# First layer of a four-layer block: mixing products in two PSUM banks, a key part moved, weight loads issued earlier, low parts and one more read on GpSimd

**Profile.** How to read it: one execution, slowest core, us unless ns; L and a number is a source line. 1 busy time by engine, 2 the same in 40 slices (tenths; PEclk the granted TensorE clock), 3 DMA queues, 4 the chain that set the end, 5 groups by cost and what they waited for, 6 DMA issues and landing times.

```text
span 368.9 us, 6846 instructions; the slowest of 8 cores (368.7 to 369.1 us)
## 1 busy us (share of the span) xinstructions
PE 361.5 (98%) x2450; PEld 306.4 (83%) x2450; DVE 205.4 (56%) x539; ACT 196.1 (53%) x479; POOL 148.8 (40%) x178
## 2 busy tenths in 40 slices
PE   8999999999999999999999999999999999999997
PEld 5588898988868887889789999878999998887776
DVE  4589656479826886302345656534665654128930
ACT  3256234468933898251656655442756652527833
POOL 2235233653322662342347756552658745000010
PEclk9999999999999999999999999999999999999999
DMA  6999835711210500039993000075000000000000
GB/s 169 295 307 242 278 87 125 219 36 56 84 59 0 144 4 0 2 112 290 339 324 132 1 3 0 2 206 166 0 3 1 2 0 2 0 0 2 4 2 14
DMA packets 9381, 34.21 MB, mean 93 GB/s; under 512 B 1058, under 2 KB 2180, under 8 KB 7428
## 3 DMA queue, kind: packets, MB, share of 16 engines
q1 hardware_dynamic: 9060, 32.72, 29.4%
q10 hardware_dynamic: 288, 1.05, 1.2%
HBM read 33.64 MB, written 0.13 MB: 92 GB/s over the span
## 4 chain that ended last, share of the span: by engine, by line
PE 85%; DVE 10%; issue 2%; ACT 1%; DMA 1%; SPq 0%; ACTq 0%
PE ps L1650 8%; PE ps L1630 7%; PE ps L403 7%; PE ps L1661 6%; PE ps L1611 5%; PE ps L651 5%; PE ps L1641 4%; PE ps L628 3%; PE ps L380 3%; DVE z_a L1414 3%; PE ps L1186 2%; DVE z_a L1009 2%; PE ps L2051 2%; PE ps L1238 2%; PE ps L1200 2%
## 5 line engine op out<-in xcount | busy, mean ns | idle before, releaser
L1848 POOL TENSOR_TENSOR z_a<-z_a,z_w 128x512 f32<-128x512 f32 x32 | 33.2, 1039 | 45.4 <-DVE z_w L1782 45.4
L1716 ACT ACTIVATE z_a<-ps,z_w 128x257 f32<-128x257 f32 x64 | 29.8, 471 | 18.7 <-DVE z_w L1774 18.7
L1725 ACT ACTIVATE z_a<-ps 128x512 f32<-128x512 f32 x32 | 19.1, 597 | 30.1 <-PE ps L1641 30.1
L1630 PE MATMUL ps<-kv_zone,z_w 128*128 128x257 f32 x128 | 33.2, 382 | 0.2
L607 POOL TENSOR_TENSOR w_lo<-z_s,w_hi 128x512 fp32r<-128x512 f32 x22 | 28.1, 1279 | 13.0 <-ACT w_hi L602 5.3
L1650 PE MATMUL ps<-z_a,kv_zone 128*128 128x256 f32 x128 | 33.0, 380 | 0.0
L1792 DVE TENSOR_SCALAR w_hi<-ps,cols 128x256 fp32r<-128x256 f32 x32 | 15.5, 484 | 27.4 <-PE ps L1650 27.4
L1774 DVE TENSOR_REDUCE z_w<-ps 128x2 f32<-128x514 f32 x32 | 22.2, 693 | 13.5 <-PE ps L1630 13.5
L1323 ACT ACTIVATE z_a<-z_a 128x256 f32<-128x256 f32 x64 | 27.8, 500 | 0.7 <-DVE z_a L1414 0.5
L1630 PEld LDWEIGHTS ps<-kv_zone,z_w 128*128 128x128 f32 x128 | 22.0, 190 | 2.8 <-DVE z_w L1765 1.0
L1405 DVE SCALAR_TENSOR_TENSOR ps<-ps,z_a 128x512 f32<-128x512 f32 x32 | 21.1, 694 | 5.2 <-PE ps L1186 5.2
(11 more groups left out here) (278 smaller groups left out, 919.8 us busy)
## 6 DMA issues: line engine op xcount, KB each, us to landing
z_s<-wkv_dram SPq DMA_DIRECT2D x32, 256.0 KB, 3.8
z_w<-w_dram SPq DMA_DIRECT2D x2, 1024.0 KB, 7.7
z_s<-wq_dram SPq DMA_DIRECT2D x1, 2048.0 KB, 10.5
z_a<-wo_dram SPq DMA_DIRECT2D x1, 2048.0 KB, 17.9
z_a<-wq_dram SPq DMA_DIRECT2D x1, 2048.0 KB, 14.0
z_w<-wo_dram SPq DMA_DIRECT2D x1, 2048.0 KB, 19.6
z_a<-fc_dram SPq DMA_DIRECT2D x2, 1024.0 KB, 23.6
z_s<-l_w_dram SPq DMA_DIRECT2D x2, 1024.0 KB, 12.1
```

The costliest lines, as they stand in the source:

```text
L1630: m = pe.matmul(ps[:, 2 * (h % 2) + q, 0:KEYS], qT[(h // 2) % 2][:, h % 2, q * P:(q + 1) * P], kT[a][:, h, :], start=True, stop=True)
L1716: m = s.activation(pr[h % 2][:, q, :], ps[:, 2 * (h % 2) + q, 0:KEYS], ACT.Exp, bias=small["neg"][h % 2][:, q:q + 1], accum_out=small["sum ...
L1848: g.tensor_tensor(part, part, wide(small["inv"][h % 2], 2, [P, TC, T]), ALU.mult).then_inc(S("l2_norm"), 1)
```

**Timings so far.**

| | before |
|---|---|
| median of 3 runs | 371.51 us |
| time of the profiled execution | 371.15 us |
| its span, slowest core | 369.1 us (368.7 to 369.1 over the cores) |
| granted TensorE clock | 1.0 on all cores |
| TensorE busy, of the span | 361.5 us, 98% |
| VectorE / ScalarE / GpSimd busy | 205.4 / 196.1 / 148.8 us |

**Task.**

```python
xn = ln(x); sx = token_shift(xn) - xn
xxx = tanh((xn + sx * maa_x) @ maa_w1).reshape(b, l, 5, 1, 32)
xxx = matmul(xxx, maa_w2).reshape(b, l, 5, E)        # five mixing products
x5 = xn[:, :, None] + sx[:, :, None] * (maa_stack + xxx)
w = exp(-exp(time_decay + tanh(x5[:, :, 1] @ decay_w1) @ decay_w2))
r, k, v = x5[:, :, 3] @ Wr.T, x5[:, :, 0] @ Wk.T, x5[:, :, 2] @ Wv.T
g = silu(x5[:, :, 4] @ Wg.T)
# per head (32 heads of 8): s_t = k_t v_t^T + w_t * s_(t-1); out_t = r_t (u k_t v_t^T + s_(t-1))
x = x + group_norm(out) * g @ Wo.T
x = x + sigmoid(xr @ ffn_Wr.T) * (square(relu(xk @ ffn_Wk.T)) @ ffn_Wv.T)
# then: self and cross attention + MLP; two cross attentions (16 heads of 128) + MLP; a resampler layer
```

**Patch.** Seven things: (1) the last 32 mixing channels get a bank of their own (`maab`); their two products come after the 128-column ones, one before the first pair of `mix` products and one between the two pairs, and the fifth `mix` product comes after `dec2`; (2) the halves of key part K0 move behind `dec1` and behind the first four spreads, and the banks of K0, the spreads and V0 change with it; (3) ScalarE issues the two loads of `w0` when x has landed, ahead of its wait for `cols`; (4) the third addition of `x5` goes from GpSimd to VectorE; (5) `low_part` 0 and 1 go from VectorE to GpSimd; (6) one `read` goes from VectorE to GpSimd (six to seven); (7) for the second half of the channels the `bonus` term is multiplied first, not last, in the sum.

```diff
@@ -152,10 +152,11 @@
     def pinned(owner, **at):
         return [(name, owner, pin) for name, pin in at.items()]
 
-    p = norm("a", (4, 5)) + pinned("s", maa=0) + [(f"mix{f}", "v", n + 1) for n, f in enumerate(MIX_ORDER[:4])]
-    p += pinned("s", K0=5) + [(f"mix{MIX_ORDER[4]}", "v", 0)] + pinned("s", dec1=1, k=2) + pinned("w", dec2=6) + pinned("s", v=3) + pinned("r", r=7)
-    p += pinned("v", vb0=4, vb1=5, vb2=0, vb3=1, vb4=2) + pinned("s", K1=3) + pinned("v", vb5=4)
-    p += pinned("s", g=5) + pinned("v", bonus=0, vb6=1, vb7=2) + pinned("s", K2=3, V0=4) + pinned("v", y0=5, y1=0, var=6)
+    p = norm("a", (4, 5)) + pinned("s", maa=0) + [(f"mix{f}", "v", n + 1) for n, f in enumerate(MIX_ORDER[:2])]
+    p += pinned("s", maab=6) + [(f"mix{f}", "v", n + 3) for n, f in enumerate(MIX_ORDER[2:4])] + pinned("s", dec1=1, k=2)
+    p += pinned("w", dec2=6) + [(f"mix{MIX_ORDER[4]}", "v", 0)] + pinned("s", v=3) + pinned("r", r=7)
+    p += pinned("v", vb0=4, vb1=1, vb2=0, vb3=2) + pinned("s", K0=5) + pinned("v", vb4=4) + pinned("s", K1=3) + pinned("v", vb5=1)
+    p += pinned("s", g=5) + pinned("v", bonus=0, vb6=2, vb7=4) + pinned("s", K2=3, V0=1) + pinned("v", y0=5, y1=0, var=6)
     p += pinned("s", V1=7, K3=0) + pinned("v", rs=1) + pinned("s", K4=2) + tokens("wo", (3, 4)) + pinned("s", V2=5, K5=6)
     p += norm("f", (7, 0)) + pinned("s", V3=1) + pinned("v", kk=2) + pinned("s", rr=3) + tokens("fv", (4, 5)) + pinned("s", K6=6, V4=7, K7=0)
     p += norm("b", (6, 2)) + fill('b', 3) + tokens("ao", (4, 5), "s") + norm("c", (6, 2)) + tokens("co", (4, 5), "s") + norm("d", (6, 1))
@@ -335,7 +336,7 @@
         def wide(ap, n, shape):
             return ap.unsqueeze(n).broadcast_to(shape)
 
-        POOL_READS = 6
+        POOL_READS = 7
         turns = BankTurns(bank_plan(), ps, S("bank_full"), {"v": S("bank_free_v"), "s": S("bank_free_s"), "w": S("scan"), "r": S("read_v")},
                           {"dec2": EC * S0, "r": EC * S0 // 2 - POOL_READS})
         LN = {n: k for k, n in enumerate("afbcdghi")}
@@ -739,22 +740,30 @@
                 pe.matmul(ps[:, NB - 1, 0:T], ident[:, :], still[:, :], start=True, stop=True)
 
             pe.wait_ge(S("maa_in"), 48)
-            bank = turns.open(pe, "maa")
-            for k in range(EC):
-                pe.wait_ge(S("t1"), k + 1)
-                pe.matmul(bank[:, 0:T], maa_w1[:, k, 0:P], t1[:, k, :], start=(k == 0), stop=(k == EC - 1), skip_group_check=True)
-                m = pe.matmul(bank[0:RANK, T:2 * T], maa_w1[:, k, P:MIX * RANK], t1[:, k, :], start=False, stop=(k == EC - 1),
-                              skip_group_check=True)
-            turns.close(m)
-            pe_part(pe, "K0", (0,))
-            pe.wait_ge(*turns.emptied("maa"))
-            for n, f in enumerate(MIX_ORDER):
-                if n == 4:
-                    pe_part(pe, "K0", (1,))
+            bank, bank_b = turns.open(pe, "maa"), turns.open(pe, "maab")
+
+            def mixing_b(k):
+                m = pe.matmul(bank_b[0:RANK, 0:T], maa_w1[:, k, P:MIX * RANK], t1[:, k, :], start=(k == 0), stop=(k == EC - 1))
+                if k == EC - 1:
+                    turns.close(m)
+
+            def mix(f):
                 w, r = (maa_w2a, RANK * f) if f < 4 else (maa_w2b, 0)
                 src = xx1a if f < 4 else xx1b
                 pe_channels(pe, turns.open(pe, f"mix{f}"), lambda k, e: w[r:r + RANK, e * P:(e + 1) * P],
                             lambda k: src[r:r + RANK, :], kc=1)
+
+            for k in range(EC):
+                pe.wait_ge(S("t1"), k + 1)
+                m = pe.matmul(bank[:, 0:T], maa_w1[:, k, 0:P], t1[:, k, :], start=(k == 0), stop=(k == EC - 1))
+            turns.close(m)
+            mixing_b(0)
+            pe.wait_ge(*turns.emptied("maa"))
+            mix(MIX_ORDER[0])
+            mix(MIX_ORDER[1])
+            mixing_b(1)
+            mix(MIX_ORDER[2])
+            mix(MIX_ORDER[3])
 
             def mix_ready(f):
                 pe.wait_ge(S("x5"), MIX_ORDER.index(f) + 1)
@@ -771,6 +780,7 @@
             for k in range(EC):
                 m = pe.matmul(bank[0:DEC, 0:T], dec_w1[:, k, :], mixed(1)[:, k, :], start=(k == 0), stop=(k == EC - 1))
             turns.close(m)
+            pe_part(pe, "K0", (0,))
             pe.wait_ge(S("w0_in"), 16)
             project("k", 0, W0.index('Wk'))
 
@@ -793,7 +803,8 @@
                     else:
                         pe.wait_ge(S("read_v"), n - POOL_READS + 1)
                     for j in range(2 * i, 2 * i + 2):
-                        pe.matmul(bank[:, 0:T], centre[:, j, :], st[:, e, j, 0:T], start=(j == 0), stop=False)
+                        m = pe.matmul(bank[:, 0:T], centre[:, j, :], st[:, e, j, 0:T], start=(e == 0 and j == 0), stop=(e == 1 and j == S0 - 1))
+                return m
 
             def read_end(e, bank):
                 pe.wait_ge(*turns.emptied("bonus"))
@@ -801,15 +812,17 @@
 
             pe.wait_ge(*turns.emptied("dec1"))
             pe_channels(pe, turns.open(pe, "dec2"), lambda k, e: dec_w2[:, e * P:(e + 1) * P], lambda k: d1[:, :], kc=1)
+            pe.wait_ge(*turns.emptied("maab"))
+            mix(MIX_ORDER[4])
             project("v", 2, W0.index('Wv'))
             pe.wait_ge(S("w0r_in"), 16)
             project("r", 3, W0.index('Wr'))
             pe.wait_ge(S("spread_set"), 1)
             for n in range(4):
                 spread(n)
-            pe_part(pe, "K1", (0,))
+            pe_part(pe, "K0", (1,))
             spread(4)
-            pe_part(pe, "K1", (1,))
+            pe_part(pe, "K1")
             spread(5)
             project("g", 4, W0.index('Wg'))
             pe.wait_ge(S("centre_in"), 16)
@@ -831,8 +844,9 @@
             pe_part(pe, "V0", (1,))
             read_end(0, bank_y0)
             bank = turns.open(pe, "y1")
-            read_pairs(1, bank, range(4))
-            read_end(1, bank)
+            pe.wait_ge(*turns.emptied("bonus"))
+            pe.matmul(bank[:, 0:T], centre[:, S0, :], bv[:, 1, :], start=True, stop=False)
+            turns.close(read_pairs(1, bank, range(4)))
             pe_part(pe, "V1", (0,))
             pe.wait_ge(S("consts_in"), 16)
             bank = turns.open(pe, "var")
@@ -880,10 +894,11 @@
             pe_part(pe, "K7")
 
         def act_layer0(s):
+            s.wait_ge(S("x_in"), 16)
+            s.dma_start(z_a[:, 0:2 * EC * E], d['w0'][:, 0:2 * EC * E]).then_inc(S("w0_in"), 16)
+            s.dma_start(z_a[:, 2 * EC * E:4 * EC * E], d['w0'][:, 2 * EC * E:4 * EC * E]).then_inc(S("w0r_in"), 16)
             s.wait_ge(S("cols_in"), 16)
             s.activation(warm[:, :], cols[:, 0:1], ACT.Tanh)
-            s.dma_start(z_a[:, 0:2 * EC * E], d['w0'][:, 0:2 * EC * E]).then_inc(S("w0_in"), 16)
-            s.dma_start(z_a[:, 2 * EC * E:4 * EC * E], d['w0'][:, 2 * EC * E:4 * EC * E]).then_inc(S("w0r_in"), 16)
             act_norm(s, "a", 'a_ln1_w', 'a_ln1_b')
             s.wait_ge(S("ident_in"), 16)
             s.activation(spread_v.rearrange("p d (h j) -> p d h j", j=S0),
@@ -892,9 +907,9 @@
             s.wait_ge(S("ctx_in"), 16)
             s.activation(ctx_hi[:, :, :], ctxT[:, :, :], ACT.Copy).then_inc(S("ctx_hi"), 1)
             bank = turns.wait_full(s, "maa")
-            s.activation(xx1a, bank[:, 0:T], ACT.Tanh)
-            turns.done(s.activation(xx1b, bank[0:RANK, T:2 * T], ACT.Tanh), "maa")
-            act_part(s, "K0")
+            turns.done(s.activation(xx1a, bank[:, 0:T], ACT.Tanh), "maa")
+            bank = turns.wait_full(s, "maab")
+            turns.done(s.activation(xx1b, bank[0:RANK, 0:T], ACT.Tanh), "maab")
             bank = turns.wait_full(s, "dec1")
             turns.done(s.activation(d1, bank[0:DEC, 0:T], ACT.Tanh), "dec1")
             act_rows(s)
@@ -906,14 +921,15 @@
                  .then_inc(S("w_exp"), 1)
             s.wait_ge(S("w_exp"), EC)
             s.activation(two(decay), rkvw["w"], ACT.Exp, scale=-1.0).then_inc(S("w_done"), 1)
-            act_split(s, 0)
             bank = turns.wait_full(s, "v")
             s.activation(v_hi[:, :, :], two(bank), ACT.Copy).then_inc(S("v_hi"), 1)
-            act_split(s, 1)
+            act_split(s, 0)
             s.wait_ge(S("v_lo"), EC)
             turns.done(s.activation(rkvw["v"], two(bank), ACT.Copy), "v")
             turns.wait_full(s, "r")
             s.activation(rkvw["r"], two(received), ACT.Copy).then_inc(S("r_out"), 1)
+            act_split(s, 1)
+            act_part(s, "K0")
             act_part(s, "K1")
             bank = turns.wait_full(s, "g")
             turns.done(s.activation(gate, two(bank), ACT.Silu), "g")
@@ -981,16 +997,14 @@
                     i = v.scalar_tensor_tensor(out=mixed(f)[:, e, :], in0=bank[:, e * T:(e + 1) * T],
                                                scalar=col('a_maa_stack', f * EC + e), in1=sx[:, e, :], op0=ALU.add, op1=ALU.mult)
                 turns.done(i, f"mix{f}")
-                if n < 2:
+                if n < 3:
```

(9 more changed lines are left out.)

**After the run.** Slower: a run takes 1.7% more time than it did.

The changed kernel takes 377.78 us (377.45 to 378.31, four runs) against 371.51 us: ratio 1.0174, 95% interval 1.0154 to 1.0194. It is slower by 6.3 us. (In every comparison executions in which a whole die ran at a lower clock are left out; of the last experiment two of four remained.)

The account below looks back on a forecast made before the run. The prediction took TensorE's own order of work as the bound where the change acts. Its terms, +1.0 +0.1 -0.35 -0.45 = +0.3 us, gave 371.8 us, range 370.2 to 373.2 us.

Parts of the forecast that it names:

- the strongest way to slower: Weights issued at 3.8 us share DMA engines with `cols` and ctxT; both late by half: 2 to 3 us, about 374.5 us.
- TensorE's own order of work is the bound: From 8 to 60 us TensorE waited only 0.6, 0.2 and 0.2 us; helping VectorE or GpSimd returns little more.
- Two pairs of mix products cost 1.0 us more: Mix products in two pairs with a 128-row product between them cost TensorE about 1.0 us more than four together.
- The rest of the sum: The forecast's other terms: earlier mix products, key work behind the spreads, waits regained before bonus and at the reads' end.
- the mix products start 1.4 us sooner: First tanh no longer waits for the last 32 columns, so mix products start about 1.3 us earlier than 11.96 us.
- from the first spread to g: The spreads are followed by 0.9 us more of key work, K0's halves having moved behind.
- from g to the first bonus product: The wait before the bonus product, with its restart, comes back: about 0.35 us.
- from there to the first product behind the reads: At the end of the reads 0.45 us comes back, VectorE having one read (0.6 us) less.
- +0.3 us: Forecast net change of the whole kernel: +1.0 +0.1 -0.35 -0.45 us, giving 371.8 us.

Follow-up runs that it names:

- the last experiment: Changed kernel with the `w0` loads issued where they were before and the four mix products in one go: 372.13 and 372.02 us.

**Why the prediction was wrong.**

**The main cause.** The kernel is 6.3 us slower because two 512 KB weight loads are issued 1.3 to 2.3 us earlier, ahead of the wait for `cols` (the table of small constants, 127 KB), and take DMA time from small loads that are needed soon. The load of ctxT (the transposed `ctx`, 256 KB) landed 6.9 to 8.2 us after its issue on seven of eight cores (4.1 to 4.9 us before, on all); ScalarE rounds ctxT ahead of the first tanh; the mix products wait for that tanh; TensorE stood idle for 2.4 us on the slowest core, and its granted clock then was 0.50 (1.2 of 2.4 GHz) for some 8 us. With those two loads put back to their old place and all the rest of the change kept, the kernel took 371.5 us beside 371.4. In the old kernel the early issue alone gave 376.9 us. Both are measured, so this is shown and not argued. Through which load the loss comes depends on the order: in the old one TensorE waited longest for the weights of K0, the first key part of layer 2. The page "DMA: Bandwidth & Descriptors" of the Trainium skill, section "Issuing engines are not separate DMA queues", says that loads issued by ScalarE and by SyncE run on the same 16 DMA engines and interleave; the 8.2 us of ctxT beside 4.5 agree.

**How the loss divides.** With matmuls on zeros in the idle time, the load still late, the kernel took 374.0 us at full clock: 2.6 us are the delay, 3.8 us the clock. The Trainium skill ("TensorE: Matmul & The Clock Gate", "Part 1: The HAM clock gate (the "warmup" mystery)") says that TensorE's clock has these two levels and that activity releases the throttle; on the slowest core the trace agrees with 1.00 before the gap, 0.50 behind it, and 1.00 when the gap was filled.

**The step that failed: the early weight loads were named as the strongest way to slower, but left out of the sum and priced too low.** The prediction said that they share the DMA engines with `cols` and ctxT, and that with both late by half of 4.3 us the kernel would shift by 2 to 3 us, to about 374.5 us. It put this at nothing in its sum of 371.8 us and closed the range at 373.2 us. The DMA share was already 0.90 or more on every core from 5 to 10 us before the change, and ctxT was issued only 0.2 us ahead of the weights on the slowest core and 0.1 us behind them on two others, so some delay was to be expected and belonged in the sum. The price lacked the clock: 2 to 3 us is about what the delay alone cost (2.6 us), and the clock cost 3.8 us more. Of the two loads named, `cols` hardly suffered (4.5 us against 3.4 on the slowest core, 3.7 against 4.3 on core 3) and ctxT did (8.2 against 4.5). The weights of dec1, the first decay product, which were not named, did too (8.9 against 6.3 us): with the rounding of ctxT put behind the tanh the kernel still took 374.3 us, TensorE waiting 0.7 to 1.5 us for these weights on every core. Why ctxT was spared on one core (4.7 us) while the dec weights took 9.3 there stays open.

**"TensorE's own order of work is the bound" held only while the loads were in time.** It described the kernel before. That the first half of K0 no longer stands in the time of the tanh is not what failed, though: in the old order, with the two loads issued early, this half waited up to 3.9 us for its own weights, and the kernel took 376.9 us.

**"Two pairs of mix products cost 1.0 us more" had the right size and the wrong cause.** From the first mixing product to the end of v and r TensorE now does one half of K0 (1.13 us) less and takes as long as before (14.1 us to the first spread both times, core 3, the two loads put back). But the pairs are not the reason: dec1 cannot start before VectorE's first x5. With the four put back together TensorE waited 1.2 us at that place, and dec1 started 2.87 us behind the first mix product in both forms. In the kernel before, K0's second half and the fifth mix product stood in that time; the half that was moved out has to be paid for later. The prediction added up TensorE's work and did not ask when its input would be there.

**The rest of the sum came out as forecast.** With the two loads put back, core 3 against core 3 before: the mix products start 1.4 us sooner behind the first mixing product (1.3 were forecast); from the first spread to g it is 0.9 us longer (0.9); from g to the first bonus product 0.37 us shorter (0.35); from there to the first product behind the reads 0.50 us shorter (0.45). Together the six other parts gave 371.5 us beside 371.4 (interval of the ratio 0.9977 to 1.0037), where +0.3 us was forecast.

**What to carry to other kernels.**

Before a large load is moved forward, read the share of the DMA engines in that stretch and list which small loads are in flight there and what waits for each: with the engines at 0.9, two loads of 512 KB issued 1.3 to 2.3 us earlier made the others late. A wait of TensorE should be priced with the clock behind it, here 2.6 us of delay and 3.8 us of clock. Independent work in front of a wait covers it only if the work's own loads are in time: in the old order the key part that stood there waited up to 3.9 us itself. And where a reordering adds work to one engine, ask first whether it would have waited at that place for another engine, and what had been filling that wait.

**What the runs showed of the hardware that was not expected.**

- The length of a wait alone does not say whether the clock falls. 1.2 us before dec1 left it at 1.0 on all eight cores with the four mix products together, and so did 1.3 us on core 0 of the changed kernel; 1.37 us on core 2, with the two weight loads put back, was followed by 0.50, and that core's span was 2 to 3 us longer than the others'. In one execution, with the rounding of ctxT behind the tanh, cores 4 and 2 waited 1.5 and 1.4 us before dec1 and stayed at 1.00, while core 6 waited 1.33 us and fell to 0.50. Before the mix products of the changed kernel core 7 waited 2.1 us and stayed at 1.00, while core 2 waited 1.9 us and fell to 0.50. What decides it stays open.
- Which load is late changes from core to core in one execution: on core 0 of the changed kernel ctxT took 4.7 us and the dec weights 9.3, on core 1 7.2 and 7.9.
- Within one execution the cores on which a large load goes out a little earlier are those on which a small one of the other queue is late. With the two weight loads at their old place, behind the wait for `cols`, they went out at 4.46 and 4.89 us on two cores, and the dec weights took 7.5 and 7.4 us; where they went out from 5.10 us on, 4.5 to 5.5 us. In the kernel before it was 6.3 and 6.1 us where they went out at 5.06 and 4.94 us, and 4.3 to 5.2 us on the other six cores (5.18 to 5.97 us). It is not the only reason: with the four mix products together the dec weights took 6.3 and 6.0 us on two cores although the large loads went out at 5.78 and 6.78 us.
